# Attention transfers laid out anew: queries by stack row, values in column pairs, packed masks

**Profile.** The page is one execution under the profiler, slowest core; times in us unless marked ns, Lnnn a source line. Parts: engine busy times, 40 slices in busy tenths (PEclk is TensorE's granted clock), DMA queues, the critical chain, the costliest instruction groups (busy, mean ns, idle before and its releaser), DMA issues.

```text
span 1307.5 us, 36488 instructions; the slowest of 8 cores (1292.4 to 1307.5 us)
## 1 busy us (share of the span) xinstructions
PE 1144.1 (88%) x16072; PEld 982.4 (75%) x16072; DVE 822.2 (63%) x1355; ACT 432.8 (33%) x837; POOL 458.4 (35%) x420
## 2 busy tenths in 40 slices
PE   0977999999997999999999997599676999999997
PEld 0643888888886888888888885355376999999996
DVE  6825888986992111112333335955558999999996
ACT  1443676765764000001100001000024555555542
POOL 0335474211100600001000001945236777777751
PEclk9985998986997999999999998799897999999998
DMA  9368678887644000000000000000000000000000
GB/s 250 75 163 186 124 146 155 159 145 131 144 83 179 3 3 3 3 3 3 3 3 2 3 3 2 1 1 0 1 1 1 2 1 2 7 1 1 8 1 7
DMA packets 64246, 65.42 MB, mean 50 GB/s; under 512 B 16513, under 2 KB 59985, under 8 KB 63577
## 3 DMA queue, kind: packets, MB, share of 16 engines
q1 hardware_dynamic: 53417, 56.01, 19.3%
q0 software_dynamic: 3536, 4.06, 2.2%
q10 hardware_dynamic: 7136, 3.02, 1.0%
HBM read 56.43 MB, written 10.69 MB: 51 GB/s over the span
## 4 chain that ended last, share of the span: by engine, by line
PE 70%; DVE 9%; DMA 8%; issue 5%; POOL 4%; SPq 2%; DVEq 1%; ACT 1%; POOLq 0%; ACTq 0%
PE ps L1246 25%; PE ps L1364 14%; PE ps L1282 6%; PE ps L1349 6%; PE ps L1184 4%; DVE pad L1573 4%; DMA pad<-values 3%; PE ps L1171 3%; POOL work L666 2%; PE ps L1112 2%; PE ps L1159 2%; DMA qparts<-work 2%; PE ps L1315 2%; PE ps L1213 1%; DMA XG<-in_x 1%
## 5 line engine op out<-in xcount | busy, mean ns | idle before, releaser
L1246 PE MATMUL ps<-pad,w1T 128*64 128x96 f32 x6840 | 327.0, 249 | 34.0 <-DVE pad L1573 33.9
L1246 PEld LDWEIGHTS ps<-pad,w1T 128*64 128x64 f32 x6840 | 291.3, 137 | 68.8 <-DVE pad L1573 67.0
L1364 PE MATMUL ps<-Fwin,pad 128*128 128x176 f32 x1296 | 220.1, 316 | 10.7 <-issue 5.7
L1573 DVE SCALAR_TENSOR_TENSOR pad<-ps,pad 128x96 f32<-128x96 f32 x190 | 48.9, 258 | 285.1 <-PE ps L1246 285.1
L1364 PEld LDWEIGHTS ps<-Fwin,pad 128*128 128x128 f32 x1296 | 196.2, 192 | 12.6 <-issue 7.1
L750 POOL TENSOR_TENSOR pad<-pad 128x768 f32<-128x768 f32 x108 | 160.7, 1489 | 83.9 <-PE ps L1349 64.7
L666 POOL TENSOR_TENSOR work<-pad 128x392 f32<-128x392 f32 (+1 forms) x52 | 72.5, 1423 | 195.3 <-DVE pad L1449 195.3
L1015 ACT ACTIVATE pad<-ps 128x384 f32<-128x384 f32 x216 | 94.3, 488 | 92.8 <-PE ps L1349 92.5
L1349 PE MATMUL ps<-cst,pad 128*128 128x128 f32 x693 | 98.0, 277 | 11.9 <-POOL pad L750 7.4
L782 ACT ACTIVATE tiny<-tiny 128x1 f32<-128x1 f32 x4 | 0.8, 202 | 321.2 <-DVE tiny L1440 321.2
L1514 DVE TENSOR_REDUCE pad<-ps 128x8 f32<-128x968 f32 x72 | 83.6, 1162 | 36.7 <-PE ps L1159 36.3
(11 more groups left out here) (219 smaller groups left out, 1613.4 us busy)
## 6 DMA issues: line engine op xcount, KB each, us to landing
pad<-qparts SPq DMA_DIRECT2D x72, 192.0 KB, 6.4
pad<-values SPq DMA_DIRECT2D x144, 64.3 KB
qparts<-work SPq DMA_DIRECT2D x12, 576.0 KB, 4.3
XG<-in_x SPq DMA_DIRECT2D x4, 1152.0 KB, 12.5
XG<-in_x SPq DMA_DIRECT2D x12, 384.0 KB, 9.4
work<-in_L_conv_feat_s SPq DMA_DIRECT2D x1, 4096.0 KB
work<-kparts SPq DMA_DIRECT2D x36, 96.0 KB, 4.3
pad<-in_qmask POOLq DMA_DIRECT2D x12, 264.0 KB, 5.4
```

Of the source, the lines that this page charges most:

```text
L1246: m = mm(ps[o, bank, 0:W], w1T[:, t, o], rows[:, src, t:t + W], start=False, stop=(t == 8))
L1364: i = mm(ps[:, 3 * (c % 2) + j // 2, 256 * (j % 2):256 * (j % 2) + WINS * CPG], PTS[(2 * c + j // 3) % 4][0:WK, 128 * (j % 3):128 * (j % 3 ...
L1573: V.scalar_tensor_tensor(out=rw, in0=ps[:, bank, 0:W].unsqueeze(1), scalar=0.0, in1=rw, op0=ALU.max, op1=ALU.add).then_inc(S["row_new"], 1)
```

**Timings so far.**

| | us |
|---|---|
| time, median of 3 (1306.0 to 1317.72) | 1316.22 |
| the profiled execution's own time | 1309.59 |
| its span on the slowest core | 1307.5 |
| PE busy | 1144.1 (88%) |
| DVE busy | 822.2 (63%) |
| ACT busy | 432.8 (33%) |
| POOL busy | 458.4 (35%) |

**Computes.**

```python
def _L0_conv_ref(x, qkv_w, qkv_b, proj_w, proj_b):
    qkv = depthwise_conv3x3(x, qkv_w) + qkv_b          # 3 x 128 channels
    q, k, v = to_heads(qkv[:, 0]), to_heads(qkv[:, 1]), to_heads(qkv[:, 2])
    k_win = k[:, R, Cc]                                # the window of each query
    v_win = v[:, R, Cc]
    logits = jnp.einsum('bijnd,bipjqnd->bijnpq', q * scale, k_win)
    attn = jax.nn.softmax(logits.reshape(B, H, W, HEADS, KS * KS), axis=-1)
    out = jnp.einsum('bijnpq,bipjqnd->bijnd', attn, v_win)
    return conv1x1(out, proj_w) + proj_b
# then: message passing row by row, a 3x3 convolution, a deformable convolution
```

**Patch.**

- `qparts` has the order part, dimension, head, query, so that a stack's row is one run of 12,288 bytes instead of eight of 1,536; the store of a row of tiles is three DMAs instead of one.
- `values` holds for each key position the values of its column and of the column 4 further on. Each block of values is stored twice, in whole blocks. A tile whose two windows lie 4 columns apart loads both with one DMA with runs of 1,088 bytes instead of two with runs of 544; the last tile of a row, whose windows are the same, loads one copy for both halves; the first tile of a row still has two loads.
- The masks are bf16 pairs packed in f32 on the host, and are loaded without conversion. After the first two rows of tiles only the 11 rows of the row mask are loaded, on the queue of SyncE after the six query loads, and no longer by GpSimd.
- The reloads of x count on two semaphores instead of one.

```diff
+VSHIFT = 4
+def value_loads(n):
+    tc = n % TC
+    return 1 if window(2 * tc + 1) - window(2 * tc) in (0, VSHIFT) else 2
...
-    return qmask.reshape(KR + KC, -1), kmask.reshape(KR + KC, -1)
+    def packed(m):
+        return np.ascontiguousarray((m.reshape(KR + KC, -1).view(np.uint32) >> 16).astype(np.uint16)).view(np.float32)
+    return packed(qmask), packed(kmask)
...
             def queries_out(tr):
                 sp.wait_ge(S["q_split"], 2 * tr + 2)
-                sp.dma_start(qparts[tr % 2].rearrange("j c n -> c j n"), Qsp[tr % 2]).then_inc(S["q_out"], 16)
+                for j in range(3):
+                    sp.dma_start(qparts[tr % 2, j].rearrange("d h n -> h d n"), Qsp[tr % 2][:, j]
+                                 ).then_inc(S["q_out"], 16)
...
                 for slot, part in enumerate(Q_PARTS):
-                    sp.dma_start(Qst[tr % 2][HD * slot:HD * (slot + 1)],
-                                 qparts[tr % 2, part].rearrange("(h d) n -> d h n", d=HD)
+                    sp.dma_start(Qst[tr % 2][HD * slot:HD * (slot + 1)], qparts[tr % 2, part]
                                  ).then_inc(S[f"q_in{tr % 2}"], 16)
+                if tr >= 2:
+                    m = qmask[0:KR, ROWQ // 2 * tr:ROWQ // 2 * (tr + 1)]
+                    sp.dma_start(Qstf[tr % 2][STACK:STACK + KR], m.unsqueeze(1).broadcast_to([KR, HEADS, ROWQ // 2])
+                                 ).then_inc(S[f"qr_in{tr % 2}"], 16)
...
-                for e in range(2):
-                    c = window(2 * tc + e)
-                    sp.dma_start(VT[n % VBUFS][0:KEYS, e].rearrange("p h d -> p (h d)"),
-                                 values[r:r + KR, c:c + KC]).then_inc(S[f"vt_in{n % VBUFS}"], 16)
+                pairs = values[VSHIFT:VSHIFT + KP * KP].rearrange("(r c) e n -> r c e n", c=KP)
+                if value_loads(n) == 1:
+                    c = window(2 * tc)
+                    e = 1 if tc == TC - 1 else 2
+                    sp.dma_start(VT[n % VBUFS][0:KEYS, 0:e].rearrange("p e h d -> p (e h d)"),
+                                 pairs[r:r + KR, c:c + KC, 0:e].rearrange("r c e n -> r c (e n)")
+                                 ).then_inc(S[f"vt_in{n % VBUFS}"], 16)
+                else:
+                    for e in range(2):
+                        c = window(2 * tc + e)
+                        sp.dma_start(VT[n % VBUFS][0:KEYS, e].rearrange("p h d -> p (h d)"),
+                                     pairs[r:r + KR, c:c + KC, 0]).then_inc(S[f"vt_in{n % VBUFS}"], 16)
...
-            g.dma_start(Kst[STACK:KDIM], kmask.unsqueeze(1).broadcast_to([KR + KC, HEADS, KP * KP])
+            g.dma_start(Kstf[STACK:KDIM], kmask.unsqueeze(1).broadcast_to([KR + KC, HEADS, KP * KP // 2])
                         ).then_inc(S["km_in"], 16)
...
             def prepare(n):
                 tr, tc = divmod(n, TC)
-                if tc == 0 and 1 <= tr < TR - 1:
-
-                    g.wait_ge(S["s_ready"], TC * tr)
-                    load_masks(tr + 1)
...
-                at = 8 * i
-                for a in range(2):
-                    act.dma_start(values[at + a:at + 8:2].rearrange("j b c -> b j c"),
-                                  vS[i][SUB * a:SUB * (a + 1)].rearrange("p j h d -> p j (h d)")
-                                  ).then_inc(S[f"vt_out{i}"], 16)
+                for e in range(2):
+                    at = VSHIFT + VB * i - VSHIFT * e
+                    act.dma_start(values[at:at + VB, e].rearrange("(j p) n -> p j n", j=4),
+                                  vS[i].rearrange("p j h d -> p j (h d)")).then_inc(S[f"vt_out{i}"], 16)
...
-    qparts = nc.dram_tensor("qparts", (2, 3, C, ROWQ), BF16, kind="Internal").ap()
-    values = nc.dram_tensor("values", (KP, KP, HEADS * VW), F32, kind="Internal").ap()
+    qparts = nc.dram_tensor("qparts", (2, 3, HD, HEADS, ROWQ), BF16, kind="Internal").ap()
+    values = nc.dram_tensor("values", (VSHIFT + KP * KP, 2, HEADS * VW), F32, kind="Internal").ap()
```

More of the change, by code:

```diff
@@ L175, in build_program @@
         rows = pad[:].rearrange("p (h w) -> p h w", w=RP)
+        Kstf = work[:, 0:HEADS * KP * KP // 2].rearrange("p (h n) -> p h n", h=HEADS)
         Kst = work[:, 0:HEADS * KP * KP // 2].bitcast(BF16).rearrange("p (h n) -> p h n", h=HEADS)
@@ L218, in carve @@
             return v
-        Qst = [carve(HEADS * ROWQ // 2).bitcast(BF16).rearrange("p (h n) -> p h n", h=HEADS) for _ in range(2)]
+        Qraw = [carve(HEADS * ROWQ // 2) for _ in range(2)]
+        Qstf = [x.rearrange("p (h n) -> p h n", h=HEADS) for x in Qraw]
+        Qst = [x.bitcast(BF16).rearrange("p (h n) -> p h n", h=HEADS) for x in Qraw]
         Q_FREE = [-(-((tr + 1) * HEADS * ROWQ // 2) // (16 * PW)) for tr in range(2)]
@@ L311, in build_program @@
         band_zero band_in0 band_in1 q_scaled gq_ps band_ready q_ready kv_ps k_ev v_ev qc_ps qc_ev
-        km_in k_rest k_round k_split k_out0 k_out1 k_in q_round q_split q_out q_in0 q_in1 qm_in0 qm_in1
-        x_back s_ready vt_ps vt_ev vt_out0 vt_out1 vt_out2 vt_out3 vt_out4 vt_out5 s_sub p_ready pt_ps pt_ev o_ready o_norm ot_ps ot_ev pj_ps l0_x
+        km_in k_rest k_round k_split k_out0 k_out1 k_in q_round q_split q_out q_in0 q_in1 qm_in0 qm_in1 qr_in0 qr_in1
+        x_back0 x_back1 s_ready vt_ps vt_ev vt_out0 vt_out1 vt_out2 vt_out3 vt_out4 vt_out5 s_sub p_ready pt_ps pt_ev o_ready o_norm ot_ps ot_ev pj_ps l0_x
         row_ps row_new
@@ L468, in queries_out @@
                 sp.wait_ge(S["q_split"], 2 * tr + 2)
-                sp.dma_start(qparts[tr % 2].rearrange("j c n -> c j n"), Qsp[tr % 2]).then_inc(S["q_out"], 16)
+                for j in range(3):
+                    sp.dma_start(qparts[tr % 2, j].rearrange("d h n -> h d n"), Qsp[tr % 2][:, j]
+                                 ).then_inc(S["q_out"], 16)
             def queries_in(tr):
-                sp.wait_ge(S["q_out"], 16 * (tr + 1))
+                sp.wait_ge(S["q_out"], 16 * 3 * (tr + 1))
                 if tr < 2:
@@ L479, in queries_in @@
                 for slot, part in enumerate(Q_PARTS):
-                    sp.dma_start(Qst[tr % 2][HD * slot:HD * (slot + 1)],
-                                 qparts[tr % 2, part].rearrange("(h d) n -> d h n", d=HD)
+                    sp.dma_start(Qst[tr % 2][HD * slot:HD * (slot + 1)], qparts[tr % 2, part]
                                  ).then_inc(S[f"q_in{tr % 2}"], 16)
+                if tr >= 2:
+                    m = qmask[0:KR, ROWQ // 2 * tr:ROWQ // 2 * (tr + 1)]
+                    sp.dma_start(Qstf[tr % 2][STACK:STACK + KR], m.unsqueeze(1).broadcast_to([KR, HEADS, ROWQ // 2])
+                                 ).then_inc(S[f"qr_in{tr % 2}"], 16)
                 sp.dma_start(X[:, 8 * W * tr:8 * W * (tr + 1)], xf[:, 8 * W * tr:8 * W * (tr + 1)]
-                             ).then_inc(S["x_back"], 16)
+                             ).then_inc(S[f"x_back{tr % 2}"], 16)
             def values_in(n):
@@ L588, in load_masks @@
             def load_masks(tr):
-                m = qmask[:, ROWQ * tr:ROWQ * (tr + 1)]
-                g.dma_start(Qst[tr % 2][STACK:KDIM], m.unsqueeze(1).broadcast_to([KR + KC, HEADS, ROWQ])
+                m = qmask[:, ROWQ // 2 * tr:ROWQ // 2 * (tr + 1)]
+                g.dma_start(Qstf[tr % 2][STACK:KDIM], m.unsqueeze(1).broadcast_to([KR + KC, HEADS, ROWQ // 2])
                             ).then_inc(S[f"qm_in{tr % 2}"], 16)
@@ L839, in query_round @@
                     if tr >= 2:
-                        act.wait_ge(S["q_out"], 16 * (tr - 1))
+                        act.wait_ge(S["q_out"], 16 * 3 * (tr - 1))
                 else:
@@ L1150, in scores @@
                     pe.wait_ge(S[f"q_in{tr % 2}"], 16 * 6 * (tr // 2 + 1))
-                    pe.wait_ge(S[f"qm_in{tr % 2}"], 16 * (tr // 2 + 1))
+                    if tr < 2:
+                        pe.wait_ge(S[f"qm_in{tr % 2}"], 16)
+                    else:
+                        pe.wait_ge(S[f"qr_in{tr % 2}"], 16 * (tr // 2))
                 if n >= 2:
@@ L1174, in weigh @@
             def weigh(n):
-                pe.wait_ge(S[f"vt_in{n % VBUFS}"], 16 * 2 * (n // VBUFS + 1))
+                pe.wait_ge(S[f"vt_in{n % VBUFS}"], 16 * sum(value_loads(m) for m in range(n % VBUFS, n + 1, VBUFS)))
                 if n >= 2:
@@ L1184, in weigh @@
                         i = mm(ps[64 * e:64 * e + 64, 6 + n % 2, 256 + VW * h:256 + VW * h + VW],
-                               PT[0:KEYS, 128 * h + 64 * e:128 * h + 64 * e + 64], VT[n % VBUFS][0:KEYS, e, h],
+                               PT[0:KEYS, 128 * h + 64 * e:128 * h + 64 * e + 64],
+                               VT[n % VBUFS][0:KEYS, 0 if n % TC == TC - 1 else e, h],
                                start=True, stop=True)
@@ L1534, in add_attention @@
                 if tc == 0:
-                    v.wait_ge(S["x_back"], 16 * (tr + 1))
+                    v.wait_ge(S[f"x_back{tr % 2}"], 16 * (tr // 2 + 1))
                 v.wait_ge(S["pj_ps"], n + 1)
```

**Effect.** The kernel now needs 2.2% more time.

The changed kernel took 1340.88 us (1334.03 to 1350.76) against 1314.16 us for the kernel before, a ratio of 1.0219 with a 95% interval of 1.018 to 1.0259: 26.7 us slower. In some executions one die shows a lower granted clock; those are left out of all ratios here.

The account below looks back on a forecast made before the run. It took TensorE and VectorE to bound the attention, from 127 to 397 us, with transfers feeding them. Savings of 5 + 1.5 + 3 less 1.5 gave 8 us, hence 1308 us, range 1293 to 1321 us.

Parts of the forecast that it names:

- TensorE stands still for transfers only 8.9 us, so that is all they can give back: In the attention, TensorE's waits, 1.8 us for values and 7.1 us for query stacks, are what faster transfers can return directly.
- 5 us of the query waits go, because a load is one piece a partition instead of eight: At the attention's query loads, one piece per partition instead of eight was to remove 5 us of TensorE's waits.
- Two more issues for each query store cost 1.5 us at the start: At the start, two more issues per query store and the values written twice were to cost about 1.5 us.
- The change halves what the masks read and drops their column part in later rows: In the attention's mask loads, bytes read halve and the column part goes after two image rows; no separate time given.
- 1.5 us of value waits go: At the attention's value loads, halved pieces and a saved second issue for most were to remove 1.5 us of waits.
- One chance in four that a stretch at the lower clock goes, 3 us: In the attention's stretch at clock 0.55, removing a 2.6 us gap might save about 11 us, chance one in four: 3 us.
- It ends slower if the second copy of the values delays the first query store: Before the attention, 1.2 MB more values, some 8 us, might delay it: about 1324 us; slower by over 1%, chance 0.09.

**Why the prediction was wrong.**

The main cause of the 26.7 us: in the changed kernel the stack of a row of tiles, queries and row mask, reached TensorE later, TensorE stopped for it at the row's first score, and the clock fell behind such stops. Stops for the row mask came to 7.4 us per core, where there were none before, and 27 of the 54 falls of the clock in the middle of the attention came behind one of them; before there were 23 falls in all. Undoing either cause of the lateness brought back over half of the loss: with the row mask's load issued ahead of the queries the ratio to the kernel before fell from 1.0219 to 1.0071, and with the old way of the queries to 1.008. The value part moved the time by nothing that can be told: alone it gave 0.9985 (0.9941 to 1.0029), and without it the change still cost 1.98%. Per core, stops of TensorE around the attention rose from 11.4 to 24.1 us and time at the lower clock from 39.1 to 77.9 us; the attention grew from 278.5 to 303.2 us. That a stop brings the fall behind it is read from their order in the traces and was not tested alone.

Of the two parts alone, the new way of the queries made the kernel 0.84% slower (0.39 to 1.29) in just this manner. The row mask behind the queries on SyncE's queue made it 0.56% slower (0.20 to 0.92), but in the main by other stops, whose cause stays open (see the end of this section).

- *TensorE stands still for transfers only 8.9 us, so that is all they can give back.* As a bound on the gain this held. It was read as if the waits could only shrink, and 4.2 us of it was one stop ahead of the attention's very first score, not one that comes back with every row. The queries of a row were just in time before the change: the last load landed 0.8 us on the mean before TensorE reached the row. So lateness shows up as stops. With the new queries alone the path from store to last landing grew by 1.2 us a row, 12 us in 10 rows, and the stops at the rows' first scores, the very first left out, grew from 3.6 to 11.8 us.
- *5 us of the query waits go, because a load is one piece a partition instead of eight.* This is the step that failed: the stops at first scores did not fall, they rose from 4.3 to 13.4 us per core, and the loads gained nothing. Pieces of 1,536 and 12,288 bytes ran at 9.0 and 9.1 GB/s, and from the first load's issue to the last landing it took 11.7 us before and 11.9 us after. The Trainium skill, "DMA: Bandwidth & Descriptors", section Specifications, gives 512 bytes as the least transfer for line rate; by that rule there was nothing to gain above it, and the trace agrees in that both sizes ran at one rate.
- *Two more issues for each query store cost 1.5 us at the start.* The term was too small, and it was put in one place although the store comes once a row. At the start the attention began 4.6 us later (125.9 us against 121.3). In the rows it was not the issues: with masks and values changed, three stores in the old order left the kernel as fast as one store did (ratios 1.0069 and 1.008). The store in the new order sent 8 landings of its data and one more instead of 16, and the loads waited 1.0 to 1.4 us longer behind its issue than behind three stores in the old order. The Trainium skill, "DMA: Bandwidth & Descriptors", section "Why a DMA increments its semaphore by 16 and not by 1", says that the number of engines is the largest up to 16 that divides the slowest dimension of both sides; here that dimension is the 8 heads, and the landings agree. That this is the whole of the store's delay was read from the traces and not tested alone.
- *The change halves what the masks read and drops their column part in later rows.* The prediction counted the bytes and put the new place of the load at nothing. The mask had come by GpSimd ahead of need; now its row part is issued behind six query loads and landed 1.1 us after them on the mean, and TensorE waited for it at first scores 7.4 us per core. With the same load issued ahead of the query loads the kernel came down from 1.0219 to 1.0071.
- *1.5 us of value waits go.* With the value part alone they did, from 2.8 to 0.8 us per core, and the waits for queries at later rows went too, from 3.4 us to none. The kernel was no faster: stops with no shown releaser grew from 5.3 to 9.8 us there. Beside the other two parts the value waits did not fall (3.7 us).
- *One chance in four that a stretch at the lower clock goes, 3 us.* It was right that stops and such stretches belong together, and the sign was wrong: the falls in the middle of the attention went from 23 to 54 on the eight cores, each behind a stop of TensorE. At the lower clock a tile took 5.69 us instead of 3.25 us, so that 38.8 us more of it is worth, by estimate, some 17 us, the largest single item of the loss.
- *It ends slower if the second copy of the values delays the first query store.* The direction came true, but not by this way, so it was luck: with the value part alone the attention began 3 us later, was 3 us shorter, and the kernel was as fast as before.

Open stays why the row mask costs when the queries are as before. There TensorE waited only 2.0 us per core for the mask at first scores, while its waits for queries fell, and all stops at first scores came to 5.5 us against 4.3; with the values in pairs beside it, issuing the mask ahead did not shorten the attention (289.8 us against 289.4 us with it behind). What grew with it is stops that no transfer or engine is shown to end, 4.8 to 11.6 us per core with the mask part alone, and 35 of that kernel's 42 falls of the clock came behind such stops. Those at the scores left out, nearly all of these stops, 35 of 37 there and 21 of 23 in the kernel before, end 1.3 to 1.8 us after a packet of 16,384 bytes on the instruction queue, which suggests late instructions; no run tested that, nor why they should be later with the mask's load on SyncE's queue. The 0.8% that stays with the old queries is of this kind, with 33 of 36 falls behind such stops; of the 34 falls that stay with the mask's load ahead, 18 are, and 13 came behind waits for queries. Whether queries and masks cost more together than their sum of 1.40% can't be told either, as the intervals are too wide.

**What to carry to other kernels.**

Where a chain of waits runs through a transfer although the engine hardly stops for it, the transfer may be just in time: compare its landing with the time at which the engine gets there, price a change by how much later it may land, once per repetition, and add the time at the lower clock that follows a stop. Before making pieces longer, look in a trace whether long ones run at a higher rate than the short ones that are there; here they did not, and the landings of the store and the order in the queue counted. A small load moved from a queue of its own to the end of a busy one can become the last to land, whatever bytes it saves. And a wait that goes is not yet time that goes: the value part took waits away, and other stops came in their place.

**What the runs showed of the hardware.**

- TensorE's clock fell to its lower level, 1.2 GHz, behind single stops of 1 to 2 us in otherwise dense work, and stayed there for 3.4 to 20.5 us; other stops of up to 2.1 us were followed by no fall. The Trainium skill, "TensorE: Matmul & The Clock Gate", Part 1, describes such a gate with the levels 1.2 and 2.4 GHz; PEclk of 0.51 and 1.00 in neighbouring windows agrees.
- A DMA engine moved pieces of 1,536 and 12,288 bytes at the same 9.0 to 9.1 GB/s, while six loads of 16 partitions each were under way.
- A store with the 8 heads outermost in DRAM sent 8 landings of its data (and one more), and the same data stored in the old order 16; the loads behind it began 1.0 to 1.4 us later.
